# GpSimd's scatters of a group in three runs instead of two

## The chip, the cores and the metric

The kernel runs on one core of a Trainium2 chip. The metric is the device time of one execution in microseconds, the median of several. An execution that is profiled leaves a trace; the timed runs are others, and leave none.

## The reference, cut to what matters

32 images of 3 x 224 x 224 become 14 x 14 patches of 16 x 16, embedded into 192 channels, and are put in the order of a Hilbert curve on a 16 x 16 grid (256 tokens, clamped at the edge). 77 text tokens are appended to each image, so L = 333. Then come one attention layer without matrix attention and one mixture of experts:

```
h = concat(patch_embed(x) in curve order, txt)            # (32, 333, 192)
q = layernorm(h)
key = pointwise(depthwise_conv9(q)) ; w = softmax9((key * q) @ ak)   # per head of 16 channels
h = h + sum over 9 taps of w * (q @ pt)[shifted by the tap]
x = layernorm(h) ; top 2 of 8 experts by x @ Wg, softmax over the two
h = h + sum over k of weight_k * expert_k(x)              # up 192 -> 2 x 512, silu gate, down 512 -> 192
```

Each expert takes at most 1598 tokens of each of the two choices, in order of the tokens.

## The kernel before, in words

The program has two blocks, one after the other. The first does everything up to the experts' inputs, the second the experts. The diff touches the first alone.

**Tiling.** The 32 images are 16 pairs (`NPAIR`) and 8 groups of four images (`NG`, two pairs each). A loop over `it` from 0 to 7 is written out on each engine by hand; pass `it` does the pairs `p = 2*it` and `p+1`, so a pass is also a group. Three stages of different groups run in one pass: the convolution and scores of the pairs `p` and `p+1`, the weighted window sum and second layer norm of the groups `it-1` and `it-2`, and the sending of rows of group `it-3`. Each group's 128 partitions hold 11 token rows each (`R = 11`), in two slices of rows (0 to 5 and 6 to 10, `SLICES`).

**PE's order in a pass.** `conv` and `values` of pair `p` (three tiles), `patch(p+2)`, `transposes(p+1)`, `scores(p)`, `conv` and `values` of `p+1` with the router's small matmuls of group `it-2` woven in, `patch(p+3)`, `transposes(p+2)`, `scores(p+1)`, `counts_before`. `patch` (L1150) is 24 fp32 matmuls for each of two halves of the tokens, and the last one of a half raises `h_ready`. `transposes` (L1162) makes three groups of three fp32 transposes; each raises `tq_ready`, and the third waits until ScalarE has copied the first (`qT_done`).

**ScalarE's part.** `moments` (L516) sums for the first layer norm, `normalise` (L546) applies it and raises `qn_ready`, `tiles_out` (L559) waits for `tq_ready` and copies each transposed group twice (L565, L566), `scores_out` and `values_out` empty PE's other banks.

**DVE's part.** `attend` (L738) after each convolution, `patches_out`, the nine products and sums of the window (L792, L810; 1152 wide for the first slice, 960 for the second), `low_tiles` (L747) which the last third of each `conv` waits for, and for the router `top_two`, `offsets` and `places` (L880). `places` of a group writes the words beside the token rows and the slot numbers; it waits for `rows_sent` of two groups earlier, as the buffers of rows and slots are double.

**GpSimd's part (POOL).** It has one queue in order. `pair_norm(p)` (L429) is four small operations between ScalarE's `moments` and `normalise`. `slice_norm` (L434) is the same for the second layer norm. `low_parts` (L441) writes the low halves of the token rows. `scatter` (L448) sends a group's rows to their slots in DRAM: 22 indirect DMAs (`NSC`, 11 rows by two choices), each of 128 rows of 784 bytes, issued by `scatter_rows` (L136, L139), all counted on the semaphore `scattered`. `SC_AT` divides the 22 into runs: `(0, 7, 22)` is 7 and 15. Ahead of the first run it waits for the slots (`idx_ready`) and the low parts (`xl_ready`); behind the last it waits until all 22 have landed, and raises `rows_sent`. In pass `it` the order on POOL is `pair_norm(2*it+1)`, `low_parts(it-2, 0)`, 7 scatters of group `it-3`, `slice_norm(it-2, 1)`, `pair_norm(2*it+2)`, 15 scatters, the wait for their landing, `low_parts(it-2, 1)`, `slice_norm(it-1, 0)`. So scatters run in the passes 3 to 7 and behind the loop; the last two groups have orders of their own there (`SC_LATE`: 10 and 12; the last group's 22 stand half in the first block and half in the second).

**SP's queue.** It loads the patches (`load_x`), stores the rows of a pair when its scores are out (`store`, L311), loads text and the window values of a group (`load_window`, L322), and stores finished rows.

Of the kernel before, what the change touches and what calls it, by code (L numbers as in the profile page):

```python
# [17 lines left out]
E, TOPK, HID = 8, 2, 512  # L18
# [18 lines left out]
NPAIR = B // 2  # L37
CT = [128, 128, TT]
ROW = 2 * D + H * K
SEG, R = 32, 11  # L40
LROWS = SEG * R + 2 * PAD
GIMG = 128 // SEG
NG = B // GIMG
# [18 lines left out]
def build(nc, x, txt, wpatch, tokb, dw, pw, pwb, akA, akB, akb, ptA, ptB, ptb, wg, wgpair, W1, W2,  # L62
# [8 lines left out]
    def wait(eng, sem, value):  # L71

        if isinstance(value, int) and value <= 0:
            return
        eng.wait_ge(sem, value)

    def settled(eng):

        eng.sem_inc(passed, 1)

    top = ExitStack()
    with top:
        def allocator(stack):
            return (lambda n, s, dt=fp32: stack.enter_context(nc.sbuf_tensor(n, s, dt)),
                    lambda n, dt=fp32: stack.enter_context(nc.psum_tensor(n, [128, 2048 // (4 if dt == fp32 else 2)], dt)),
                    lambda n: stack.enter_context(nc.semaphore(n)))
        sb, _, sem = allocator(top)
        passed = sem("passed")

# [46 lines left out]
        def scatter_rows(g, n, done):  # L136

            k, r = n // R, n % R
            nc.gpsimd.indirect_dma_start(  # L139
                out=xslots[:, :], out_offset=bass.IndirectOffsetOnAxis(ap=idx[g % 2][:, k, r:r + 1], axis=0),  # L140
                in_=xrow[g % 2][:, r, :], in_offset=None, bounds_check=NS + TS - 1, oob_is_err=False).then_inc(done, 16)
# [4 lines left out]
        with st:  # L146
# [93 lines left out]
            h_ready = sem("h_ready")  # L240
# [46 lines left out]
            LCOLS = [min(512, SLICES[0][1] * D - b * 512) for b in range(len(bankL))]  # L287
            STORES = [GIMG + int(lo < RL) for lo, _ in SLICES]
            NSC = TOPK * R
            SC_AT, SC_LATE = (0, 7, TOPK * R), (0, 10, TOPK * R)  # L290

            def loads(g, n):
                return 16 * n * GIMG * (g // 2 + 1)
# [1 line left out]
            def last(p):  # L295
                return p == NPAIR - 1
# [110 lines left out]
            @block.gpsimd  # L407
            def _(pool):
                for k, c in enumerate((-0.5, EPS, -1.0, ROOT)):
                    nc.gpsimd.memset(cst[:, k, :], c).then_inc(cst_set, 1)  # L410
                pool.wait_ge(cst_set, 4)
                pool.wait_ge(zeroed, 1)
                for v in range(2):
                    nc.gpsimd.iota(empty[v].bitcast(i32)[:, :, META // 2:META // 2 + 1],
                                   [[1, FILL_ROWS]], base=N + v * CHUNK * FILL_ROWS,
                                   channel_multiplier=FILL_ROWS).then_inc(empty_set, 1)

                def layer_norm(mean, var, tmp, res, n, done, at, back=2):

                    TTn = nc.gpsimd.tensor_tensor  # L420
                    TTn(tmp[:, 0, :], var, cst[:, 1, 0:n], ALU.add).then_inc(done, 1)  # L421
                    pool.wait_ge(done, at + 1)
                    TTn(res[:, 0, :], tmp[:, 0, :], cst[:, 0, 0:n], ALU.pow).then_inc(done, 1)
                    pool.wait_ge(done, at + 2)
                    TTn(tmp[:, 1, :], mean, res[:, 0, :], ALU.mult).then_inc(done, 1)
                    pool.wait_ge(done, at + 3)
                    TTn(res[:, 1, :], tmp[:, 1, :], cst[:, back, 0:n], ALU.mult).then_inc(done, 1)

                def pair_norm(p):  # L429
                    pool.wait_ge(var_done, p + 1)  # L430
                    wait(pool, qn_ready, p)
                    layer_norm(mean[:, :], var[:, :], tmp6, rs, 6, ln_step, NLN * p, back=3)

                def slice_norm(g, s):  # L434
                    ss, n = slice(*SLICES[s]), NSL * g + s
                    pool.wait_ge(aggr2_done, n + 1)
                    wait(pool, xn_ready, n + 1 - NSL)
                    layer_norm(mv2[:, ss, 0], mv2[:, ss, 1], tmp2[:, :, ss], rs2[:, :, ss], SLICES[s][1] - SLICES[s][0],
                               ln2_step, NLN * n)

                def low_parts(g, s):  # L441
                    ss, x16 = slice(*SLICES[s]), xrow16[g % 2]
                    pool.wait_ge(xh_ready, NSL * g + s + 1)
                    nc.gpsimd.tensor_tensor(x16[:, ss, LOB:LOA], xn[:, ss, 128:D], x16[:, ss, 128:D], ALU.subtract)
                    nc.gpsimd.tensor_tensor(x16[:, ss, LOA:META], xn[:, ss, 0:128], x16[:, ss, 0:128], ALU.subtract)\
                        .then_inc(xl_ready, 1)

                def scatter(g, half, at=SC_AT):  # L448
                    if half == 0:
                        pool.wait_ge(idx_ready, g + 1)  # L450
                        pool.wait_ge(xl_ready, NSL * g + NSL)
                        if g == 0:
                            pool.wait_ge(fill_done, 16 * NFILL)
                        settled(pool)
                    for n in range(at[half], at[half + 1]):
                        scatter_rows(g, n, scattered)
                    if half:
                        pool.wait_ge(scattered, 16 * NSC * (g + 1))
                        pool.sem_inc(rows_sent, 1)

                pair_norm(0)
                for it in range(NG):
                    pair_norm(2 * it + 1)
                    if it > 1:
                        low_parts(it - 2, 0)
                    if it > 2:
                        scatter(it - 3, 0)
                    if it > 1:
                        slice_norm(it - 2, 1)
                    if not last(2 * it + 1):  # L470
                        pair_norm(2 * it + 2)
                    if it > 2:
                        scatter(it - 3, 1)
                    if it > 1:
                        low_parts(it - 2, 1)
                    if it:
                        slice_norm(it - 1, 0)
                low_parts(NG - 2, 0)
                scatter(NG - 3, 0)
                slice_norm(NG - 2, 1)  # L480
                scatter(NG - 3, 1)
                low_parts(NG - 2, 1)
                scatter(NG - 2, 0, SC_LATE)
                slice_norm(NG - 1, 0)
                slice_norm(NG - 1, 1)
                low_parts(NG - 1, 0)
                scatter(NG - 2, 1, SC_LATE)
                low_parts(NG - 1, 1)
                pool.wait_ge(idx_ready, NG)
                pool.wait_ge(xl_ready, NSL * NG)  # L490
                for r in range(R):
                    scatter_rows(NG - 1, r, last_sent)
# [654 lines left out]
            def _(pe):  # L1147
# [71 lines left out]
                def logits(g, p):  # L1219


                    pe.wait_ge(qT_done, 3 * min(p + 1, NPAIR))
                    pe.wait_ge(kern_evac, 3 * p)
                    wait(pe, pre_read, g)
                    for n, r in enumerate(PAIRS):
                        have = sum(r + 1 >= hi for _, hi in SLICES) + 1
                        pe.wait_ge(xn_ready, NSL * g + have)
                        if n > 1:
                            pe.wait_ge(tr_evac, NQ * g + n - 1)
                        for i in range(3):  # L1230
                            mm = T_.transpose(bankT[n % 2][:, i * 128:(i + 1) * 128],
                                              xn[:, r:r + 2, :].rearrange("p r d -> p (r d)")[:, i * 128:(i + 1) * 128],
                                              idn[:, :])
                        mm.then_inc(tr_ready, 1)
                        if n:
                            route(g, n - 1)
                        yield
                    route(g, NQ - 1).then_inc(lg_ready, 1)
                    yield
# [409 lines left out]
```

## Time and profile before

| | us |
|---|---|
| three timed runs, median | 1398.53 (1397.36 to 1398.77) |
| profiled execution, span from first to last instruction | 1437.1 |
| PE busy in it | 1152.1 (80%) |
| DVE busy in it | 990.7 (69%) |
| POOL busy in it | 672.5 (47%) |
| ACT busy in it | 571.0 (40%) |
| the 176 scatters on POOL (L139) | 223.1, 1268 ns each |

The profiled execution's own time is known by its span; the page gives no further time that lies around it. Busy times are those of instructions with data; issuing, semaphore and branch instructions aren't counted. A row of a timeline has the start, the length, the engine (SPq is the queue of SP), the line, the operation, what it writes and reads, how many were merged, and in brackets the idle time ahead of it on that engine and what ended it. Ends of PE's rows are modelled.

### The profile page before, as it was taken

Reading aid. Unit: us, or ns where it says so; the run is one execution under the profiler, and the core shown is the slowest. Engines: PE = TensorE matmul, PEld = TensorE weight load, DVE = VectorE, ACT = ScalarE, POOL = GpSimd, SP = SyncE. Lnnn points to the kernel's source line nnn. Section 1 sums busy time; section 2 is a strip of 40 time slices with the busy share of each in tenths; the row PEclk is TensorE's granted clock in tenths of the full one; section 3 lists DMA queues with packets and bytes.
Section 4 is the critical chain, followed back from the end, with each engine's and each line's share of the span. In section 5 each row is a group of like instructions: output and inputs, shape, how many; then the busy total and the mean of one; then the engine's idle time right before and its main releaser. Section 6 shows DMA issues by size and latency. Waiting matters only on the chain. (4 is left out here: it accounts for less than half of the span.)

```text
span 1437.1 us, 32220 instructions
## 1 busy us (share of the span) xinstructions
PE 1152.1 (80%) x9280; PEld 959.0 (67%) x9281; DVE 990.7 (69%) x2207; ACT 571.0 (40%) x1685; POOL 672.5 (47%) x534
## 2 busy tenths in 40 slices
PE   5898796886779698675363089999999999999995
PEld 4676575665557576554233068888888888888995
DVE  5117938996979969699997367666666666666663
ACT  2433354544425354252124045444444444444442
POOL 1000220663655546375677626455545455454554
PEclk9899797997979889785685589999999999999998
DMA  9069994655626555454912174544444444444442
GB/s 312 7 171 323 329 320 136 177 162 130 187 91 187 132 153 133 108 141 123 308 45 65 54 138 57 64 63 51 61 64 53 61 63 56 59 59 58 65 63 29
DMA packets 210933, 174.42 MB, mean 121 GB/s; under 512 B 118233, under 2 KB 194439, under 8 KB 210849
## 3 DMA queue, kind: packets, MB, share of 16 engines
q1 hardware_dynamic: 166592, 114.66, 32.6%
q0 software_dynamic: 34000, 33.80, 14.4%
q10 hardware_dynamic: 10256, 24.88, 4.7%
q8 instruction: 47, 0.77, 0.2%
q14 instruction: 38, 0.30, 0.1%
HBM read 69.39 MB, written 87.89 MB: 109 GB/s over the span
## 5 line engine op out<-in xcount | busy, mean ns | idle before, releaser
L1421 POOL DMA_INDIRECT out<-yb,meta x175 | 287.6, 1644 | 302.0 <-DMA out<-yb,meta 173.7
L139 POOL DMA_INDIRECT expert_inputs<-slot_rows,slots x176 | 223.1, 1268 | 68.5 <-issue 59.1
L1448 ACT ACTIVATE silu<-bankG 128x256 f32<-128x256 f32 (+1 forms) x368 | 137.1, 373 | 295.6 <-PE bankG L1530 292.6
L1490 DVE TENSOR_TENSOR hidden<-silu,bankU 128x256 f32<-128x256 f32 (+1 forms) x368 | 150.0, 408 | 132.6 <-PE bankU L1530 84.0
L1183 PE MATMUL bankK<-normedT,conv_w 128*128 128x333 f16 x1296 | 229.9, 337 | 10.9 <-DVE normedT L752 5.6
L1183 PEld LDWEIGHTS bankK<-normedT,conv_w 128*128 128x128 f16 x1296 | 139.1, 110 | 82.5 <-DVE normedT L752 6.6
L810 DVE TENSOR_TENSOR hidden_group<-hidden_group,prod 128x960 f32<-128x960 f32 (+1 forms) x135 | 175.4, 1299 | 0.5
L792 DVE TENSOR_TENSOR prod<-window_values,kb 128x960 f32<-128x960 f32 (+1 forms) x135 | 173.4, 1291 | 3.4
L1543 PE MATMUL bankY<-expert_weights,hidden_high 128*128 x700 | 172.4, 246 | 0.9
L1544 PE MATMUL bankY<-expert_weights,hidden_high 128*128 x700 | 172.7, 247 | 0.0
L1545 PE MATMUL bankY<-expert_weights,hidden_low 128*128 x700 | 172.2, 246 | 0.0
L1444 ACT CAST hidden_high<-hidden 128x256 f16<-128x256 f32 (+1 forms) x368 | 142.9, 388 | 52.0 <-DVE hidden L1490 50.0
L1484 DVE TENSOR_TENSOR hidden_low<-hidden,hidden_high 128x256 f16<-128x256 f32 (+1 forms) x368 | 150.3, 408 | 13.4 <-ACT hidden_high L1444 1.5
L1526 PE MATMUL bankG<-xeT,expert_weights 128*128 128x256 f16 (+1 forms) x368 | 99.1, 269 | 59.4 <-DMA xeT<-expert_inputs 50.2
L421 POOL TENSOR_TENSOR tmp<-variance,pool_constants 128x6 f32<-128x6 f32 x16 | 8.4, 524 | 279.7 <-ACT normed L535 279.7
L1157 PE MATMUL bankH<-wp_sb,patches 128*128 128x192 f32 x768 | 129.6, 330 | 10.4 <-DMA tokb_sb<-in_tokb 10.4
L1157 PEld LDWEIGHTS bankH<-wp_sb,patches 128*128 128x128 f32 x768 | 127.4, 193 | 10.1 <-DMA tokb_sb<-in_tokb 10.1
L1465 DVE TENSOR_SCALAR yb<-bankY,slot_weight 128x192 f32<-128x192 f32 x175 | 65.3, 413 | 65.8 <-PE bankY L1545 65.8
L1526 PE MATMUL bankU<-xeT,expert_weights 128*128 128x256 f16 (+1 forms) x368 | 99.1, 269 | 0.1
L1529 PE MATMUL bankG<-xeT,expert_weights 128*128 128x256 f16 (+1 forms) x368 | 98.8, 269 | 0.0
L1528 PE MATMUL bankG<-xeT,expert_weights 128*128 128x256 f16 (+1 forms) x368 | 98.8, 268 | 0.0
L1530 PE MATMUL bankG<-xeT,expert_weights 128*128 128x256 f16 (+1 forms) x368 | 98.7, 268 | 0.0
(202 smaller groups left out, 2445.2 us busy)
## 6 DMA issues: line engine op xcount, KB each, us to landing
patches<-in_x SPq DMA_DIRECT2D x16, 1536.0 KB, 9.0
expert_inputs<-slot_rows ACTq DMA_DIRECT2D x6, 3430.0 KB, 20.1
token_rows<-rowbuf SPq DMA_DIRECT2D x32, 492.0 KB
window_values<-token_rows SPq DMA_DIRECT2D x32, 264.0 KB
hidden_group<-token_rows SPq DMA_DIRECT2D x32, 264.0 KB
window_values<-token_rows SPq DMA_DIRECT2D x32, 192.0 KB
kb<-token_rows SPq DMA_DIRECT2D x32, 148.5 KB
token_rows<-rowbuf SPq DMA_DIRECT2D x32, 148.0 KB
```

The costliest lines, as they stand in the source:

```text
L139: nc.gpsimd.indirect_dma_start(out=xslots[:, :], out_offset=bass.IndirectOffsetOnAxis(ap=idx[g % 2][:, k, r:r + 1], axis=0), in_=xrow[g % ...
L792: return V.tensor_tensor(to[:, 0:(hi - lo) * D].rearrange("p (a d) -> p a d", d=IPG), vx[g % 2][:, (lo + k) * D:(hi + k) * D].rearrange("p ...
L810: added[k] = done(V.tensor_tensor(acc, acc, prod[k % 2][:, 0:(hi - lo) * D], ALU.add))
L1157: mm = T_.matmul(bankH[c][:, m * D:(m + 1) * D], xb[u][:, m, kc * TI + c * 128:kc * TI + c * 128 + 128], wp_sb[:, kc, :], start=(kc == 0), ...
L1183: mm = T_.matmul(bankK[(u + t) % 2][:, 0:L], conv_w[:, t // 2, part_, k, :], qT[u][:, half, t, k:k + L], start=(n == 0), stop=(n == 3 * K ...
L1421: nc.gpsimd.indirect_dma_start(out=out[:, :], out_offset=bass.IndirectOffsetOnAxis(ap=to, axis=0), in_=yb[v][:, c, :] if real else yb[v][0 ...
L1484: V.tensor_tensor(hl[v][:, j, 0:s], hf[j % 2][:, 0:s], hh[v][:, j, 0:s], ALU.subtract)\
L1490: V.tensor_tensor(hf[j % 2][:, 0:s], sg[j % 2][:, 0:s], bankU[j][:, 0:s], ALU.mult)\
L1526: T_.matmul(o, w(0, lo), high, start=True, stop=False)
L1543: T_.matmul(o, hh[v][:, j, cs], w(0, j), start=(j == 0), stop=False)
L1544: T_.matmul(o, hh[v][:, j, cs], w(1, j), start=False, stop=False)
L1545: mm = T_.matmul(o, hl[v][:, j, cs], w(0, j), start=False, stop=(j == NJ - 1))
```

## The change

The 22 scatters of a group are divided 7, 7 and 8. The second run stands behind `slice_norm(it-2, 1)` and ahead of `pair_norm(2*it+2)`. The third stands where the 15 stood, behind that pair norm, and ahead of it POOL waits until `h_ready` says that both halves of `patch(2*it+3)` are through. That wait is there in the passes 3 to 6; in pass 7 there is no such pair, and no next pair norm. The wait for the landing now follows the run that ends with scatter 22, which also keeps it behind the second run of `SC_LATE`.

```
-            SC_AT, SC_LATE = (0, 7, TOPK * R), (0, 10, TOPK * R)
+            SC_AT, SC_LATE = (0, 7, 14, TOPK * R), (0, 10, TOPK * R)
...
                     for n in range(at[half], at[half + 1]):
                         scatter_rows(g, n, scattered)
-                    if half:
+                    if at[half + 1] == NSC:
                         pool.wait_ge(scattered, 16 * NSC * (g + 1))
                         pool.sem_inc(rows_sent, 1)
...
                     if it > 1:
                         slice_norm(it - 2, 1)
+                    if it > 2:
+                        scatter(it - 3, 1)
                     if not last(2 * it + 1):
                         pair_norm(2 * it + 2)
                     if it > 2:
-                        scatter(it - 3, 1)
+                        if 2 * it + 3 < NPAIR:
+                            pool.wait_ge(h_ready, 2 * (2 * it + 4))
+                        scatter(it - 3, 2)
...
                 scatter(NG - 3, 1)
+                scatter(NG - 3, 2)
                 low_parts(NG - 2, 1)
```

## Rows read from the trace of the kernel before

**Rows 1.** The page's first line: span of the profiled execution.
```profile
span 1437.1 us, 32220 instructions
```

**Rows 2.** Stretches: from:to, length, busy time of each engine, granted clock, DMA.
```profile
452.00:538.00 86.00, 66.74 (x432) 53.62 (x430) 72.77 (x116) 37.47 (x120) 47.32 (x43) 0.84 0.53 148
...
834.00:1437.00 603.00, 577.83 (x5768) 505.77 (x5766) 375.47 (x1188) 258.97 (x738) 299.94 (x184) 0.99 0.46 61
```

**Rows 3.** Timeline of PE: pass 5, then third transposes of passes 3, 4, 6.
```profile
452.65 0.51 PE L1169 MATMUL bankT<-identity,normed 128*128 128x128 f32 x3 [0.58 <-ACT conv_attn L566]
...
485.67 7.96 PE L1157 MATMUL bankH<-wp_sb,patches 128*128 128x192 f32 x48
493.47 0.74 PE L1169 MATMUL bankT<-identity,normed 128*128 128x128 f32 x6
504.00 0.82 PE L1169 MATMUL bankT<-identity,normed 128*128 128x128 f32 x3 [9.79 <-ACT conv_attn L566]
...
332.81 0.82 PE L1169 MATMUL bankT<-identity,normed 128*128 128x128 f32 x3 [9.17 <-ACT conv_attn L566]
...
418.60 0.82 PE L1169 MATMUL bankT<-identity,normed 128*128 128x128 f32 x3 [6.53 <-ACT conv_attn L566]
...
589.74 0.82 PE L1169 MATMUL bankT<-identity,normed 128*128 128x128 f32 x3 [9.79 <-ACT conv_attn L566]
```

**Rows 4.** Timeline of ACT in pass 5; then what L565 waited for in all.
```profile
486.26 3.56 ACT L554 ACTIVATE normed<-rowbuf,rstd 128x192 f32<-128x192 f32 x9
503.17 0.44 ACT L565 CAST normedT<-bankT 128x333 f16<-128x333 f32 x1 [13.35 <-remote]
...
  remote: 52.2, 4
```

**Rows 5.** Timeline of POOL in pass 5.
```profile
450.14 1.76 POOL L139 DMA_INDIRECT expert_inputs<-slot_rows,slots  x1 [0.17 <-issue]
...
461.10 1.96 POOL L139 DMA_INDIRECT expert_inputs<-slot_rows,slots  x1 [0.31 <-issue]
...
475.51 0.60 POOL L421 TENSOR_TENSOR tmp<-variance,pool_constants 128x6 f32<-128x6 f32 x1 [9.06 <-ACT normed L535]
...
480.81 1.97 POOL L139 DMA_INDIRECT expert_inputs<-slot_rows,slots  x1 [0.17 <-issue]
...
500.28 0.98 POOL L139 DMA_INDIRECT expert_inputs<-slot_rows,slots  x1 [0.30 <-issue]
511.23 0.79 POOL L444 TENSOR_TENSOR slot_rows<-group_normed,slot_rows 128x320 f16<-128x320 f32 x1 [9.97 <-ACT slot_rows L607]
...
515.32 0.20 POOL L427 TENSOR_TENSOR rstd<-tmp,pool_constants 128x6 f32<-128x6 f32 x1
527.30 0.71 POOL L421 TENSOR_TENSOR tmp<-variance,pool_constants 128x6 f32<-128x6 f32 x1 [11.79 <-ACT normed L535]
```

**Rows 6.** Timeline of DVE in pass 6; then its waits from 280 to 622 us.
```profile
523.05 0.17 DVE L921 SCALAR_TENSOR_TENSOR slot_rows<-w,ex 128x11 f32<-128x11 f32 x1
...
526.56 1.40 DVE L772 TENSOR_TENSOR kb<-kb,akb_sb 128x1188 f32<-128x1188 f32 x1 [0.22 <-DMA window_values<-token_rows]
...
DVE conv_attn L743 <- PE bankK L1183: 29.6, 4, 7.8
DVE normedT L752 <- ACT conv_attn L566: 12.3, 4, 3.2
DVE kb L772 <- DMA window_values<-token_rows: 1.8, 2, 1.5
```

**Rows 7.** Timeline of SP's queue: the store of pair 11.
```profile
510.34 0.38 SPq L317 DMA_DIRECT2D token_rows<-rowbuf  x1
```

**Rows 8.** Timeline of POOL behind the loop: a stop inside a run, a landing.
```profile
698.39 0.98 POOL L139 DMA_INDIRECT expert_inputs<-slot_rows,slots  x1 [7.64 <-issue]
...
733.66 0.79 POOL L444 TENSOR_TENSOR slot_rows<-group_normed,slot_rows 128x320 f16<-128x320 f32 x1 [1.52 <-DMA expert_inputs<-slot_rows,slots]
```

**Rows 9.** Stretches of pass 5: columns as in rows 2, DMA share last but one.
```profile
466.00:476.00 10.00, 6.05 (x36) 4.11 (x35) 9.90 (x10) 5.83 (x27) 0.86 (x3) 0.83 1.05 269
...
482.00:502.00 20.00, 12.21 (x88) 11.61 (x85) 19.04 (x39) 4.43 (x11) 15.00 (x15) 0.86 0.23 75
```

More of the change, by code:

```diff
@@ L289, in build @@
             NSC = TOPK * R
-            SC_AT, SC_LATE = (0, 7, TOPK * R), (0, 10, TOPK * R)
+            SC_AT, SC_LATE = (0, 7, 14, TOPK * R), (0, 10, TOPK * R)
             def loads(g, n):
@@ L456, in scatter @@
                         scatter_rows(g, n, scattered)
-                    if half:
+                    if at[half + 1] == NSC:
                         pool.wait_ge(scattered, 16 * NSC * (g + 1))
@@ L469, in _ @@
                         slice_norm(it - 2, 1)
+                    if it > 2:
+                        scatter(it - 3, 1)
                     if not last(2 * it + 1):
@@ L472, in _ @@
                     if it > 2:
-                        scatter(it - 3, 1)
+                        if 2 * it + 3 < NPAIR:
+                            pool.wait_ge(h_ready, 2 * (2 * it + 4))
+                        scatter(it - 3, 2)
                     if it > 1:
@@ L481, in _ @@
                 scatter(NG - 3, 1)
+                scatter(NG - 3, 2)
                 low_parts(NG - 2, 1)
```

## The prediction

> **What bounds the kernel now.** I read the page first, then the stretches by stage, then one pass of the loop engine by engine, then the waits.
>
> The expert part, from 834 us on, has PE busy 577.83 of 603 us [rows 2]; it stands behind everything that the diff touches and keeps its length. The attention part before it consists of passes of some 86 us. In one of them PE is busy 66.74 and DVE 72.77 of 86 us [rows 2], so there DVE has the most work and yet some 13 us of idle time. The reader should look for where DVE gets its idle time, and that is one place in each pass.
>
> In the first half of a pass PE does patches, two transpose groups, and the third group 0.58 us later. In the second half the same order has 9.79 us of idle time ahead of the third group [rows 3]. What it waits for is ScalarE, which copies the first transposed group only at 503.17, "<-remote" [rows 4], although PE's rows say that both groups had ended at 493.47 + 0.74 = 494.21. "Remote" means that the wait ended with a semaphore update that belongs to no row at its time: PE's update came 9 us after the modelled end of its instruction. This happens four times, in passes 3 to 6, the ones in which scatters run (ScalarE's remote waits: 52.2 us, 4 times [rows 4]); PE's four idle times are 9.17, 6.53, 9.79 and 9.79 us [rows 3], 35.3 together, 33.0 above four times the undisturbed 0.58. Each time a run of 15 scatters goes on beside: in this pass from 480.81 until 500.28 + 0.98 = 501.26 [rows 5], and ScalarE goes on 1.9 us after its end. The run of seven earlier in the pass does nothing like it. DVE loses 29.6 us to bankK and 12.3 us to the copies in these four passes [rows 6], 41.9 us, 10.5 a pass.
>
> So the profiled execution holds 33 to 42 us that four late updates cost. Its span is 1437.1 us [rows 1]; the page lists no further time around it. The median of the timed runs, which nothing records, is 1398.53: 38.6 us less, and this lies inside 33 to 42. No other stretch has room for such a difference: the expert part, by far the longest, has 25 us in which PE is not busy. My reading is that the late updates belong to the recorded execution: many rows of PE, written while scatters are issued, hold its updates back. Then the timed runs don't have them. Without them the span would be 1395.2 to 1404.1, around the median. Everything below takes the trace with 10.5 us removed behind 494 in each of the four passes, which makes DVE nearly gapless there: 72.8 of 75.5 us.
>
> No row names the mechanism. The Trainium skill (NOTIFIC — the notification-queue block, 7.1 Overflow: three behaviours, one of which stalls the engine) has the path of the trace records push back on their producers rather than lose a record inside; by that rule such delays exist only while rows are written, and no run here shows it. The Trainium skill also gives a fixed part (Runtime: NRT & Kernel Launch, The ~15µs preamble/postamble breakdown): a profile's total stands about 6.2 us above the unrecorded time, whatever the kernel. The trace has 38.6, so 32.4 would be left for the late updates, as an estimate by that page, some 1 to 10 us of them would then be in the timed runs as well, and the change could win about 5: 1393.5.
>
> **The change, part by part.** It moves 15 of the 22 scatters of a group and adds one wait. No instruction goes, none but the wait is new. In passes 3 to 6 both apply. In pass 7 there is no next pair and no wait, so the order of the instructions stays as it was, and behind the loop too.
>
> *Scatters 8 to 14, ahead of the pair norm.* POOL waited 9.06 us for ScalarE there, from 466.45 to 475.51 [rows 5]. The pace of scatters beside DVE's wide products is (500.28 − 480.81) / 14 = 1.39 us; beside the narrow ones it is (461.10 − 450.14) / 5 = 2.19 [rows 5]. DVE does the wide ones in this stretch, so I take 1.39: 9.7 us, end 476.2, and the pair norm, 5.3 us long, ends at 481.5 in place of 480.8. ScalarE begins to normalise at 486.26 and needs 3.56 [rows 4], and PE wants the result at 493.47 [rows 3]: the norm may end at 489.9 before anybody waits, a cover of 8.4 us. By the slower pace the norm ends at 487.1: still nothing. The worst row is a stop of 7.64 us inside a run of scatters beside other loads [rows 8], and the DMA engines are full at this place too (share 1.05 [rows 9]): 489.1, or 494.7 with both, 4.8 us beyond the cover. I take 0; ends 0 and 4.8 a pass.
>
> What the Trainium skill says differs here (SBUF — State Buffer, Who interferes with whom): a tensor_tensor holds only the read side against GpSimd, so it wouldn't slow descriptor writing, and all scatters would go at one pace. The rows have 1.39 and 2.19; by the page's one pace, if that is the faster, the sum below is unchanged.
>
> *The last 8, behind patches p+3.* The added wait ends when those matmuls do, about 493.7 without late updates. At 1.39 each the scatters end at 504.8; the last lands 1.52 later [rows 8], 506.3, in place of some 502.8. Behind the wait on POOL stand the low parts and the first norm of the next slice, 511.23 to 515.52 [rows 5], 4.3 us: done at 510.6. The next pair norm begins at 527.30 − 10.5 = 516.8: 6.2 us of cover. DVE's writing of the slots, which waits until the rows are sent, begins at 523.05 − 10.5 = 512.5 [rows 6]: 6.2 us too. At the slower pace the landing is at 512.7, 0.2 late. I take the faster pace, as DVE's rows there are mostly wide products and statistics: 0. Ends: 0 and 0.2, with the stop of 7.64 added to the faster pace 1.4.
>
> *Their DMA.* A scatter occupies 0.23 × 20 / 15 = 0.31 us of all 16 engines [rows 9]. The first seven delay loads that are needed 50 us later. The last eight come beside the stores of the pair, 510.34 − 10.5 = 499.8 [rows 7], and the loads behind these end in DVE's wait for window values, 0.22 us in this pass [rows 6], 1.8 in two of the four [rows 6]. Four of the eight fall behind 499.8, where one did before: 3 × 0.31 = 0.9 us a pass, at most 7 × 0.31 = 2.2. In two passes DVE isn't waiting there. I take 0.3 a pass, 1 in all; ends −1 and 8.8.
>
> *Below nothing:* an earlier update of PE is the only gain that I can see, and it is the first rival.
>
> Sum: against the span 1437.1 of a recorded execution, −33 to −42 and +1, 1396 to 1405; against the timed median, 1398.5 + 1 = 1399.5, say 1399.
>
> **Rivals.** *The late updates are in the timed runs too.* For it: ScalarE really waits for them in the trace, and nothing in the rows says "recording". Against it: the 38.6 us would have to come from elsewhere, and no other place offers them. It would win the 33 to 42 us less what eight scatters bring back, limited by DVE's 10.5 a pass: about 1362. If a tenth to a third of the late updates is in them, it wins 4 to 12: 1387 to 1395.
>
> *The last eight end too late.* The place is DVE's writing of the slots and, with it, POOL's next norms; it decides from 2.17 us a scatter on, or from any stop of over 6.2 us. For it: the 2.19 of the narrow products and the stop of 7.64. Against it: the run of 15 goes through the same stretch of DVE's work and keeps 1.39 on the mean. With a stop 1.4, with the DMA's 0.9 to 2.2 a pass, 2.3 to 3.6; four passes, 9 to 14: up to 1413; without a stop, the DMA alone, 1402 to 1407. I put it at 1405.
>
> *It doesn't do what it says:* eight scatters beside PE's next dense convolution hold its updates back again. That would show in the recorded execution alone, by my reading, and leave the timed runs at 1399.
>
> **How the numbers follow.** The forecast (timed runs have no late updates, all moves are covered; 1396 to 1402, the last rival included) gets 0.57; late updates in all runs 0.11; a part of them 0.09; too late, 0.23. The measurement can tell about 0.2%, 2.8 us, from no change. Of the forecast's own range a bit lies beyond 1401.3 and nothing below 1395.7, so: faster 0.21, same 0.54, slower 0.25. The range takes the forecast, most of the partial case and the slower one: 1388 to 1409, leaving out the full gain of 0.11 and the tails.
>
> **What would show it.** In the changed kernel's trace: scatters in runs of 7, 7 and 8; ScalarE's copies of the transposes without "remote" waits; PE's third transposes behind the second patches after about 0.6 us; the span down by 30 us or more, to about 1400, while the timed median stays. If the median falls with the span, my reading of the 38.6 us is wrong. If DVE's first rows of the slot writing wait for the scatters, or its window-value wait grows beyond 1 us a pass, the slower rival holds. If the "remote" waits stay, the run length isn't what makes them.

## The result and the profile after

The changed kernel is slower. Nine timed runs have a median of 1409.87 us (1399.73 to 1414.65) beside 1397.36 us (1396.23 to 1403.44) of the kernel before in the same session; the ratio is estimated as 1.0064, with a 95% interval of 1.0034 to 1.0095, and isn't the quotient of the two medians (1.0090). In a second session twelve more have a median of 1402.69 and a ratio of 1.0051 (1.0029 to 1.0073). The 21 times fall into two groups with nothing between them: 13 from 1399.4 to 1405.3, which I call the quick group, and 8 from 1409.9 to 1414.7, the late group. The kernel before has one group: over a hundred times beside all these runs end at 1405.2.

The first recorded execution of the changed kernel is one of the late group (1411.29 us, 2.1 us above its span). The page of it, its span, its busy times and the group of the scatters, with busy time, mean and idle time ahead:

```profile
span 1409.2 us, 32220 instructions
...
PE 1153.0 (82%) x9280; PEld 959.3 (68%) x9281; DVE 993.4 (70%) x2207; ACT 570.1 (40%) x1685; POOL 688.8 (49%) x534
...
L139 POOL DMA_INDIRECT expert_inputs<-slot_rows,slots x176 | 235.7, 1339 | 129.4 <-PE bankH L1162 60.1
```

The lines of the changed kernel stand five lower from `moments` on, so L570 is what was L565; in the variants below the lines shift by a few more. Beside [rows 1] the span is 28 us shorter, while the timed median is not. I recorded both kernels a second time, and the second trace of the kernel before changes the picture. These are the first line of its page and what ScalarE's first copy of a transposed group (L565) waited for in all:

```profile
span 1396.6 us, 32220 instructions
...
  PE bankT L1169: 41.8, 17
```

The "remote" waits of [rows 4], 52.2 us, are gone in an execution that was recorded as well. None of the thirteen traces taken after the first has them. The 1437.1 us of [rows 1] were one execution that no other run repeated. A difference between two traces is therefore read from this second trace, not from the first.

Where the changed kernel falls behind shows on POOL, in pass 5. The timeline has start, length, engine, line, operation and the idle time ahead with its releaser. The kernel before, second trace, is first; then the changed kernel's second trace (span 1399.1, quick group); then its first (late group):

```profile
461.15 1.96 POOL L139 DMA_INDIRECT expert_inputs<-slot_rows,slots  x1 [0.17 <-issue]
...
486.74 1.32 POOL L444 TENSOR_TENSOR slot_rows<-group_normed,slot_rows 128x320 f16<-128x320 f32 x1 [5.14 <-DMA expert_inputs<-slot_rows,slots]
...
489.38 0.20 POOL L421 TENSOR_TENSOR tmp<-mean_var,pool_constants 128x6 f32<-128x6 f32 x1
...
491.40 0.29 POOL L427 TENSOR_TENSOR rstd<-tmp,pool_constants 128x6 f32<-128x6 f32 x1
```

```profile
473.11 2.01 POOL L139 DMA_INDIRECT expert_inputs<-slot_rows,slots  x1 [13.29 <-PE bankH L1162]
...
489.69 0.84 POOL L444 TENSOR_TENSOR slot_rows<-group_normed,slot_rows 128x320 f16<-128x320 f32 x1 [2.65 <-DMA expert_inputs<-slot_rows,slots]
...
491.96 0.19 POOL L421 TENSOR_TENSOR tmp<-mean_var,pool_constants 128x6 f32<-128x6 f32 x1
...
494.13 1.11 POOL L427 TENSOR_TENSOR rstd<-tmp,pool_constants 128x6 f32<-128x6 f32 x1
```

```profile
475.42 1.04 POOL L139 DMA_INDIRECT expert_inputs<-slot_rows,slots  x1 [14.45 <-PE bankH L1162]
...
488.57 0.97 POOL L139 DMA_INDIRECT expert_inputs<-slot_rows,slots  x1 [0.30 <-issue]
493.67 1.38 POOL L444 TENSOR_TENSOR slot_rows<-group_normed,slot_rows 128x320 f16<-128x320 f32 x1 [4.13 <-DMA expert_inputs<-slot_rows,slots]
...
497.29 1.35 POOL L421 TENSOR_TENSOR tmp<-mean_var,pool_constants 128x6 f32<-128x6 f32 x1
...
501.58 0.20 POOL L427 TENSOR_TENSOR rstd<-tmp,pool_constants 128x6 f32<-128x6 f32 x1
```

The last row of each is the end of `slice_norm` of the next group. The patches of p+3 end at 474.3, 472.3 and 474.6 in the three traces, so this norm is done 17.4, 22.9 and 27.2 us behind them. The same pass on ScalarE, in the same order (L596 and L601 are `normalise_slice`, L559 is `normalise`):

```profile
495.26 2.72 ACT L596 ACTIVATE group_normed<-hidden_group,rstd 128x192 f32<-128x192 f32 x6
```

```profile
495.27 2.74 ACT L601 ACTIVATE group_normed<-hidden_group,rstd 128x192 f32<-128x192 f32 x6 [0.65 <-POOL rstd L427]
```

```profile
501.81 2.74 ACT L601 ACTIVATE group_normed<-hidden_group,rstd 128x192 f32<-128x192 f32 x6 [4.86 <-POOL rstd L427]
...
506.53 3.57 ACT L559 ACTIVATE normed<-rowbuf,rstd 128x192 f32<-128x192 f32 x9 [0.56 <-POOL rstd L427]
...
510.15 1.37 PE L1174 MATMUL bankT<-identity,normed 128*128 128x128 f32 x6 [3.56 <-ACT normed L559]
...
497.02 1.57 DVE L777 TENSOR_TENSOR kb<-kb,akb_sb 128x1188 f32<-128x1188 f32 x1 [0.47 <-DMA window_values<-token_rows]
...
573.31 0.57 DVE L748 SCALAR_TENSOR_TENSOR conv_attn<-bankK,pwb_sb,conv_attn 128x333 f32<-128x333 f32 x1 [5.83 <-PE bankK L1188]
...
583.74 1.40 DVE L777 TENSOR_TENSOR kb<-kb,akb_sb 128x1188 f32<-128x1188 f32 x1 [0.48 <-DMA window_values<-token_rows]
```

In the kernel before ScalarE comes 3.6 us after the norm and doesn't wait. In the late trace it waits 4.86 us. It works in order: the normalisation of the next pair stands behind, and it waits another 0.56 us for the pair norm, which POOL too could start only behind the slice norm. So PE waits 3.56 us. From 510 to 520 us the granted clock is 0.50, the lower of PE's two levels (1.2 GHz): the six transposes behind the gap take 1.37 us where they take 0.74 in the same place of the other two traces. PE then falls behind DVE, which waits 2.18 and 5.83 us for two convolutions in pass 6. Nearly the whole loss is in this one stretch: from one start of DVE's score sums (`kb`) to the next, 497.02 to 583.74, the late trace takes 86.7 us, where the quick trace has 77.6 and the kernel before 75.9. From 505 to 592 us the granted clock is 0.78, beside 0.86 in the kernel before and 0.83 in the quick trace:

```profile
505.00:592.00 87.00, 67.97 (x447) 52.30 (x446) 83.23 (x125) 39.95 (x129) 58.93 (x49) 0.86 0.49 132
```

```profile
505.00:592.00 87.00, 64.81 (x416) 50.48 (x417) 81.76 (x124) 39.73 (x129) 57.84 (x47) 0.83 0.45 121
```

```profile
505.00:592.00 87.00, 68.78 (x399) 54.29 (x398) 74.68 (x114) 43.03 (x131) 56.35 (x47) 0.78 0.42 110
```

The third numbers after the length are DVE's: 83.23 and 81.76 us of work in 87, against 74.68. The late trace is 10.1 us longer than the quick one, and in this window DVE does 7 us less work (81.76 - 74.68). That PE's gap and the clock behind it make the loss is read from this one trace; no run changes the clock alone. A gap alone doesn't do it: the quick trace has the same start of the chain one pass later, where ScalarE waits 2.77 us for the slice norm and PE 8.88 for the pair, ahead of transposes of 1.37 us, yet DVE waits only 0.3 us in all for convolutions. At that place, the first transposes of pass 7, no patches stand ahead, and PE waits 5.73 us in the kernel before as well.

### The profile page after: what moved, and what is told of

It reads as the page before. It is cut to its first block and busy times, and to the rows that moved or that the text cites. A ratio compares the mean times of both kernels' runs of the same rounds, so it can differ in the third digit from the quotient of the medians.

```text
span 1409.2 us, 32220 instructions
## 1 busy us (share of the span) xinstructions
PE 1153.0 (82%) x9280; PEld 959.3 (68%) x9281; DVE 993.4 (70%) x2207; ACT 570.1 (40%) x1685; POOL 688.8 (49%) x534
## 5 line engine op out<-in xcount | busy, mean ns | idle before, releaser
L139 POOL DMA_INDIRECT expert_inputs<-slot_rows,slots x176 | 235.7, 1339 | 129.4 <-PE bankH L1162 60.1
L815 DVE TENSOR_TENSOR hidden_group<-hidden_group,prod 128x960 f32<-128x960 f32 (+1 forms) x135 | 171.7, 1272 | 0.5
L421 POOL TENSOR_TENSOR tmp<-variance,pool_constants 128x6 f32<-128x6 f32 x16 | 7.5, 467 | 200.1 <-ACT normed L540 200.1
```

What stands on the lines that cost most here:

```text
L139: nc.gpsimd.indirect_dma_start(out=xslots[:, :], out_offset=bass.IndirectOffsetOnAxis(ap=idx[g % 2][:, k, r:r + 1], axis=0), in_=xrow[g % ...
```

## The experiments

All were timed in several rounds beside the kernel before; ratios are estimated against its times of the same session, and needn't be the quotient of two medians.

| kernel | median us (runs) | ratio, 95% interval |
|---|---|---|
| before again | 1398.36 (12) | 1.0005, 0.9991 to 1.0019 |
| changed again | 1402.69 (12) | 1.0051, 1.0029 to 1.0073 |
| move alone | 1397.33 (11) | 0.9992, 0.9978 to 1.0006 |
| wait alone | 1402.34 (12) | 1.0026, 1.0012 to 1.0041 |
| wait for half the patches | 1398.00 (12) | 0.9999, 0.9985 to 1.0013 |
| four behind the wait | 1399.06 (12) | 1.0015, 1.0002 to 1.0028 |
| eleven behind the wait | 1433.07 (6) | 1.0242, 1.0216 to 1.0268 |
| changed, pair norm first | 1427.88 (6) | 1.0228, 1.0200 to 1.0255 |
| changed, slice norm first | 1402.16 (12) | 1.0029, 1.0016 to 1.0041 |
| move alone, slice norm first | 1400.02 (12) | 1.0001, 0.9991 to 1.0012 |
| changed, without low parts | 1400.90 (12) | 1.0005, 0.9991 to 1.0018 |
| slice norm first, without low parts | 1401.31 (11) | 1.0021, 1.0011 to 1.0031 |

**The kernel before, and the changed kernel, again.** No edit.

> The unchanged kernel, for a second trace of it. Theory 'recording' (the late updates of PE are only in a recorded execution): the timed median stays at 1396 to 1399 and the trace again shows a span of 1430 to 1440 with four remote waits of ScalarE on its copies of the transposes. Rival 'an odd execution' (the first trace caught a rare execution, recording has nothing to do with it): this trace has a span near the timed time, about 1396, no remote waits, and DVE nearly gapless in passes 3 to 6.

> The changed kernel again. Theory 'POOL is late' (the last eight scatters start only when the patches of p+3 are through, run beside DVE to about 489 in pass 5, land 4 us later, and the next slice norm and pair norm on POOL come late): times spread from 1399 to 1415 with a median near 1408, and the trace shows low_parts released by the scatters' landing and PE waiting for ScalarE's normalise at the first transposes of a pass. Rival 'chance': the median comes back at 1397 to 1400.

The first went the rival's way: span 1396.6, no remote wait. Recording alone does not make the late updates. The second had a median of 1402.69, between the 1408 of the theory and the 1400 of its rival; three of twelve times were at 1411.8 to 1413.7, so the two groups are no chance of one session. Its trace, of the quick group, shows the signs that the theory named: the low parts behind the landing, as in the kernel before too, and PE's wait of 8.88 us for ScalarE's normalisation.

**The two halves of the change.** The move alone leaves out the wait:

```
-                        if 2 * it + 3 < NPAIR:
-                            pool.wait_ge(h_ready, 2 * (2 * it + 4))
                         scatter(it - 3, 2)
```

The wait alone keeps it, and puts the second run back behind the pair norm:

```
-                    if it > 2:
-                        scatter(it - 3, 1)
                     if not last(2 * it + 1):
                         pair_norm(2 * it + 2)
                     if it > 2:
+                        scatter(it - 3, 1)
                         if 2 * it + 3 < NPAIR:
```

> The second run of seven ahead of the pair norm, without the wait for the patches: the last eight follow the pair norm at once. 'POOL is late through the wait': POOL is done with the scatters some 10 us earlier than in the changed kernel, so the loss goes: 1395 to 1399. Rival 'the seven delay the pair norm': the loss stays, 1405 to 1412. In the trace, if runs of 8 beside PE's patches also hold back PE's updates, remote waits come back with at most 4 us each.

> Seven scatters behind the pair norm as before, then the wait for the patches and the last eight. 'POOL is late through the wait': the last eight end as late as in the changed kernel, 1405 to 1412. Rival 'the seven delay the pair norm': 1396 to 1399.

The move alone costs nothing, so the wait is needed for the loss. The wait alone missed its range, by 3 us by the ratio (1398.1 times 1.0026 is 1401.7), and the rival's as well. It had no time above 1405.6, and in its trace ScalarE waited for the slice norm 2.2 us in two passes:

```profile
ACT group_normed L600 <- POOL rstd L427: 2.2, 2, 1.4
```

In pass 5 of its trace the eight take 12.9 us where they take about 14 in the changed kernel. So the wait alone has a loss, but not the late group.

**How late is too late.** The wait for the first half of the patches (`h_ready` one lower), and `SC_AT` of (0, 7, 18, 22) and (0, 7, 11, 22), with four and eleven scatters behind the wait:

```
-                            pool.wait_ge(h_ready, 2 * (2 * it + 4))
+                            pool.wait_ge(h_ready, 2 * (2 * it + 4) - 1)
```

> The last eight wait for the first half of the patches only, some 4 us earlier. Theory 'POOL is late': the two traces of the changed kernel differ by POOL in pass 5 (pair norm done at 497.4 in the quick one, at 506.5 in the slow one, where PE then waits 3.6 us for it and goes on at half clock); 4 us earlier the pair norm is never late, so no time above 1406, and the median falls from 1402 to 1410 to 1398 to 1401. Rival 'the wait as such costs, or the eight beside the stores': 1401 to 1404 with some times at 1411 to 1415 as before.

> Runs of 7, 11 and 4: four behind the wait in place of eight. A scatter there took 14.1 / 8 = 1.77 us, so POOL is through 7 us earlier than in the changed kernel, about where it is in the kernel before. 'POOL is late': 1396 to 1399, no time above 1406. Rival 'the wait as such': 1401 to 1404 with some at 1411. Third possibility: 11 scatters of 1.41 us ahead of the pair norm make that norm late (15.5 us where POOL had 9 us of idle time), 1402 or more, and PE waits for the normalise of the second pair.

> Runs of 7, 4 and 11: eleven behind the wait, 3 times 1.77 = 5.3 us later than in the changed kernel. 'POOL is late': the pair norm is late in every execution and in most passes: all times above 1408, median 1412 to 1430. Rival 'another cause': the share of slow executions stays at a third and the median at 1402 to 1405.

All three went the way of the first theory, not all in its ranges. Half the patches came as it said. Four behind cost 0.15%, at the upper end: 11 scatters ahead of the pair norm make ScalarE wait for that norm 1.8 us at most, the third possibility in part. Eleven behind lost more than the 1412 to 1430 expected. The waits of ScalarE and PE from 270 to 622 us (total, times, longest), four behind first, then eleven behind:

```profile
ACT normed L559 <- POOL rstd L427: 6.8, 4, 1.8
```

```profile
ACT group_normed L601 <- POOL rstd L427: 33.6, 4, 11.6
...
PE bankT L1174 <- ACT normed L559: 36.8, 4, 10.8
```

One of PE's four waits stands at the first transposes of pass 7, where the kernel before has 5.73 us too. Eight scatters 4 us earlier cost nothing, three more cost 2.4%. With half the patches or four behind no time is above 1403.9: the late group is gone in both. The changed kernel sits on the edge between; that differences of a few us from one execution to the next decide in which group it ends is a reading from its two traces.

**Which norm.** Here my theory named the wrong one. I took the pair norm of p+3 for what comes late and pulled it ahead of the low parts and the slice norm. The cut shows where it goes; at the head of the passes 4 to 7, where it stood, it is left out:

```
                         scatter(it - 3, 2)
+                        if 2 * it + 3 < NPAIR:
+                            pair_norm(2 * it + 3)
                     if it > 1:
                         low_parts(it - 2, 1)
```

> The changed kernel, with the pair norm of p+3 pulled ahead of the low parts and the slice norm, right behind the last scatters' landing (passes 3 to 6). 'The slow executions come from this pair norm being late': it ends 5 to 8 us earlier, so no time above 1406; the median is 1400 to 1403, as the low parts still stand beside DVE's slot arithmetic. Rival 'the slow executions have another cause' (the chip's clock, the loads): about a third of the times stays at 1410 to 1415.

It missed by 25 us, and so did its rival: all six times are above 1418. The pair norm waits for ScalarE's moments, and the slice norm now stands behind both, 29.5 us after the start of the eight in pass 5, where the quick trace has 22.1:

```profile
ACT group_normed L604 <- POOL rstd L427: 36.6, 4, 9.5
...
PE bankT L1177 <- ACT normed L562: 37.1, 4, 14.4
```

These are the two waits of eleven behind, where the slice norm ends 29.4 us after the start of the run in pass 5. What the two kernels share is the late slice norm, which ScalarE needs before it goes on to the pair. So the next edit moves that norm instead, to right behind the last scatter, ahead of the landing wait and the low parts (`then` is called there in `scatter`):

```
-                        scatter(it - 3, 2)
+                        scatter(it - 3, 2, then=lambda: slice_norm(it - 1, 0))
                     if it > 1:
                         low_parts(it - 2, 1)
-                    if it:
+                    if 0 < it < 3:
                         slice_norm(it - 1, 0)
```

> The changed kernel, with the slice norm of the next group ahead of the landing wait and of the low parts, right behind the last scatter (passes 3 to 6). New theory 'the slice norm is what comes late': ScalarE, which works in order, waits for it before it can normalise the pair (2.8 us in the quick trace at most, 4.9 in the slow one, 11.6 with eleven behind, 9.5 with the pair norm first), and PE waits for that. Here it ends 4.9 to 8.0 us earlier (landing 2.7 to 4.1, low parts 2.3 to 3.9): no wait of ScalarE for it above 1 us, no time above 1406, median 1397 to 1402. Rival 'another cause of the slow executions': a third of the times at 1410 to 1415.

The late group is gone: twelve times, none above 1406.3 (the 1406 expected was passed by 0.3), where the changed kernel had 8 of 21 above 1409. ScalarE doesn't wait for the slice norm in the trace; 2.2 us for a pair norm is what is left:

```profile
ACT normed L561 <- POOL rstd L427: 2.2, 1, 2.2
```

The median is at the upper end of the range, and 0.29% stays: the quick group has a cost of its own. It goes with the full wait as well: the wait alone has 0.26% and no late group either, and with the wait for half the patches nothing is left of it.

**The cost of the quick group.** In the quick trace DVE waits 6.7 us in all from 265 to 600 us, no more than in the kernel before (6.6). So I looked for operations of DVE that take longer while POOL works beside it. The same two rows of DVE's slot arithmetic (`keep`) in pass 3, first in the kernel before, then in the quick trace, where POOL's low parts run beside them (the last two rows):

```profile
341.49 0.17 DVE L910 TENSOR_SCALAR keep<-posk 128x22 f32<-128x22 f32 x1
341.69 0.18 DVE L912 TENSOR_TENSOR keep<-keep,val 128x22 f32<-128x22 f32 x1
```

```profile
338.02 0.78 DVE L915 TENSOR_SCALAR keep<-posk 128x22 f32<-128x22 f32 x1
338.83 1.33 DVE L917 TENSOR_TENSOR keep<-keep,val 128x22 f32<-128x22 f32 x1
...
337.98 0.79 POOL L444 TENSOR_TENSOR slot_rows<-group_normed,slot_rows 128x320 f16<-128x320 f32 x1 [2.85 <-DMA expert_inputs<-slot_rows,slots]
338.73 1.40 POOL L445 TENSOR_TENSOR slot_rows<-group_normed,slot_rows 128x640 f16<-128x640 f32 x1
```

They take 1.76 us longer, and each ends with the operation of POOL beside it (338.8 and 340.1). In pass 5 the slot arithmetic takes 1.2 us longer in this way, in passes 4 and 6 nothing, so the expectation's 1.2 to 1.8 us a pass is too much. Three kernels ask whether this is the rest: the slice norm first without the wait, the low parts left out, and both left out and first:

```
-                    if it > 1:
+                    if it == 2 or it == 7:
                         low_parts(it - 2, 1)
+                    elif it > 2:
+                        pool.wait_ge(xh_ready, NSL * (it - 2) + 2)
+                        pool.sem_inc(xl_ready, 1)
```

> Moved run of seven, no wait for the patches, and the slice norm ahead of the landing wait and the low parts. In the trace of the moved run alone, DVE's sum of normedT took 2.39 in place of 1.19 us in each of four passes beside the low parts and norms that follow 8.8 us of idle time on POOL, and its wait for window values was gone. Theory 'what POOL does beside DVE's narrow operations costs DVE the same time': with the norm first the low parts fall on wider products, 1.2 us a pass less: 1391 to 1395. Rival 'it only falls on other operations': 1395 to 1399.

> The changed kernel with the low parts of the second slice left out in passes 3 to 6 (the low halves of those token rows are not written). Theory: two costs go, the slice norm that comes late and 1.2 to 1.8 us a pass that DVE's slot arithmetic takes longer beside the low parts (in the quick trace keep<-posk and keep<-keep 0.61 and 1.15 us longer in pass 3): no time above 1406, median 1394 to 1399. Rival 'DVE's longer operations are made by scatters and norms as well, not by the low parts': median 1399 to 1403.

> The changed kernel with the slice norm right behind the last scatter, and with the low parts of the second slice left out in passes 3 to 6 (not written, as in the run before). If the late slice norm and the low parts beside DVE's slot arithmetic are the whole loss, both are gone here: 1396 to 1399, a ratio of 0.999 to 1.001. Rival 'a third cost remains (the eight scatters themselves beside DVE, or their DMA beside the stores)': 1400 to 1403, as with the slice norm first alone.

The first went the rival's way by its ratio (its median of 1400.02 lies above both ranges): it gains nothing, which fits POOL's work falling on other operations of DVE instead. The second is not decided: its median of 1400.90 is in the rival's range, its ratio of 1.0005 can't be told from none. No time of it is above 1402.9: with less work for POOL ahead of the slice norm the late group is gone here too. The third is the rival's: with both suspects gone, 0.21% stays. In these traces DVE waits longer for a DMA. DVE's waits for window values from 265 to 600 us: the kernel before, the move alone, the quick trace, without low parts, and both:

```profile
DVE kb L772 <- DMA window_values<-token_rows: 6.4, 4, 1.8
```

```profile
DVE kb L775 <- DMA window_values<-token_rows: 1.5, 1, 1.5
```

```profile
DVE kb L777 <- DMA window_values<-token_rows: 5.9, 4, 2.9
```

```profile
DVE kb L780 <- DMA window_values<-token_rows: 8.9, 5, 2.7
```

```profile
DVE kb L782 <- DMA window_values<-token_rows: 7.3, 5, 2.4
```

My reading is that with the low parts gone DVE reaches this place sooner and waits longer for the same loads, so that the low parts' price was partly hidden behind them, and that the eight scatters beside the stores and loads are a limit of their own. It isn't shown: it rests on one trace of each, and the kernel before waits 6.4 us here and the move alone 1.5 without a difference in their times. The cause of the 0.2 to 0.3% is open.

## Why the prediction was right or wrong

The likeliest case, no change, was wrong: the kernel is 0.5 to 0.6% slower, clear of the 0.2% that the measurement can tell. By the ratio, 1.0064 times 1398.53, the time is 1407.5, inside the range of 1388 to 1409, but only as the range took in the slower rival; the median of the first nine runs lies 0.9 us above the range. The rival "the last eight end too late", given 0.23, is what happened, with its sign and its price (1402 to 1413), but not at its place: that the price fits is in part luck.

- *DVE bounds the passes, and the timed runs have no late updates.* Right. The second trace has pass 4 as 75.2 and pass 5 as 75.4 us long (from first scatter to first scatter), where the prediction made it 75.5.
- *The late updates belong to the recording.* Wrong. The second trace was recorded and has none, and the recorded execution of the changed kernel is one of the timed ones. The Trainium skill's rule that records push back on their producers (NOTIFIC — the notification-queue block, 7.1 Overflow: three behaviours, one of which stalls the engine) is shown by no run here. By the Trainium skill (Runtime: NRT & Kernel Launch, The ~15µs preamble/postamble breakdown) a profile's total stands about 6.2 us above the unrecorded time; no run here shows that, as the page's span of the changed kernel lies 2.1 us below the time of the same execution. That the median would not fall with them was right for a reason that fell. What made the first execution odd is open.
- *Scatters 8 to 14 ahead of the pair norm cost nothing.* Right: 0.9992 for the move alone, with seven in 9.9 us in pass 5 of the quick trace where 9.7 were taken.
- *The last 8 behind the patches: covered.* Wrong, and this is the step that failed. Its time, 16.9 us from the end of the patches to the end of the slice norm, was 22.9 in pass 5 of the quick trace and 27.2 in the late one. The scatters took 13.9 and 14.1 us for 11.1, as their pace there was about 1.75 and not 1.39; the landing 2.7 to 4.1 for 1.5; the low parts and the norm 5.6 and 8.1 for 4.3, since POOL's small operations stretch beside DVE's wide ones (in the late trace L421 takes 1.35 us for 0.20 and ends at 498.6, as the `kb` row of 1.57 us beside it does). The slower pace was an end of the range that I didn't take. That scatters go at several paces beside DVE speaks once more against one pace for all (the Trainium skill, SBUF — State Buffer, Who interferes with whom).
- *Its cover.* I looked for who waits for POOL among the next pair norm and DVE's slot writing, 6.2 us each. The slot writing didn't wait. The pair norm did start late in the late trace, but ScalarE waited only 0.56 us more for it. The waiter was ScalarE's `normalise_slice`, 4.86 us: it stands only 3.6 us behind the slice norm in the second trace of the kernel before, and the prediction had it on no list. Its next pair, and through it PE, stand behind it.
- *Their DMA, 0.3 us a pass.* Not decided. In the last experiment 0.21% stays, 2.9 us or 0.7 a pass, near the 0.9 that I had worked out and cut, but no run shows that this is the DMA's. The sign that I named, a window-value wait beyond 1 us a pass, says nothing either: the kernel before has it (6.4 us in four waits).
- *POOL's work beside DVE's small operations* stood in no term: 1.8 us in pass 3 and 1.2 in pass 5 of the quick trace. What of it reaches the time is not shown.
- *Rival "in the timed runs too"*: no. *Rival "eight scatters hold updates back again"*: no trace after the first has a remote wait.

No version beat the kernel before by more than the measurement tells; the move alone is its equal.

## What to carry to other kernels

Before a run of work is moved behind a wait, list every engine that waits for anything queued behind it, and follow each in-order queue one step further: here the waiter was not the consumer of the moved work, but a normalisation two places behind it, with another engine's input behind that. When one profiled execution differs from all timed ones, take a second trace before building on the first. And where times fall in two groups, as here where a cover was just used up, shift the suspect a few microseconds both ways and see whether the groups merge.

## What the runs showed of the hardware

One execution in all those recorded had updates of PE's semaphores 9 us late beside a run of 15 scatters; no other did, with the same program. Beside each other, small operations of POOL and DVE can stretch until the other's ends: 1.35 us for 0.20 on POOL, 1.33 us for 0.18 on DVE. And a gap of 3.56 us on PE was followed by ten microseconds at a granted clock of 0.50, in a stretch that took 9 us longer than in the quick trace; a gap of 5.73 us in the kernel before has transposes of 1.37 us behind it as well, and no such loss.
